# Second attention's score products on all 128 partitions, with the first batch's maxima moved into the last rounds of the first attention

**Profiler page.** How to read it: one execution, slowest core, us unless ns; L and a number is a source line. 1 busy time by engine, 2 the same in 40 slices (tenths; PEclk the granted TensorE clock), 3 DMA queues, 4 the chain that set the end, 5 groups by cost and what they waited for, 6 DMA issues and landing times.

```text
span 759.2 us, 9999 instructions
## 1 busy us (share of the span) xinstructions
PE 640.0 (84%) x3206; PEld 306.3 (40%) x3206; DVE 400.4 (53%) x949; ACT 264.0 (35%) x389; POOL 116.8 (15%) x174
## 2 busy tenths in 40 slices
PE   3779888986742899999999999997634799999988
PEld 1455655664430133333333333224522444444446
DVE  1677876664751966656565665201668922222223
ACT  1331443332300055554555545553201432222211
POOL 1631433123422000000000000001320200000021
PEclk9889999998965555555555555555556999999999
DMA  7252324440113211111111111210000002211101
GB/s 260 82 213 80 117 87 121 141 141 22 49 58 85 47 28 29 28 29 43 42 29 27 28 28 29 78 42 0 1 0 0 0 1 71 105 58 58 58 1 56
DMA packets 31013, 45.05 MB, mean 59 GB/s; under 512 B 3064, under 2 KB 27264, under 8 KB 29824
## 3 DMA queue, kind: packets, MB, share of 16 engines
q1 hardware_dynamic: 30256, 40.76, 17.1%
q10 hardware_dynamic: 720, 3.83, 1.4%
HBM read 35.26 MB, written 9.12 MB: 58 GB/s over the span
## 4 chain that ended last, share of the span: by engine, by line
PE 53%; issue 22%; DVE 15%; DMA 3%; ACT 2%; POOL 2%; SPq 1%; DVEq 0%; POOLq 0%; ACTq 0%
PE PS L1689 17%; PE PS L1654 8%; PE PS L1474 6%; PE PS L1674 6%; PE PS L1439 4%; PE PS L1699 2%; DVE low L1200 2%; PE PS L1901 2%; DMA high<-in_mask_head_dram 2%; DVE high L975 2%; ACT low L708 1%; PE PS L1459 1%; PE PS L1816 1%; PE PS L1519 1%; SPq L447 1%
## 5 line engine op out<-in xcount | busy, mean ns | idle before, releaser
L1200 DVE TENSOR_REDUCE low<-PS 128x1 f32<-128x400 f32 x256 | 132.2, 566 | 77.4 <-PE PS L1654 77.3
L810 ACT ACTIVATE high<-PS 100x1024 f32<-100x1024 f32 x128 | 127.2, 1023 | 82.2 <-PE PS L1674 82.1
L1689 PE MATMUL PS<-high 100*32 100x256 f32 x1024 | 137.3, 633 | 0.9 <-ACT low L800 0.6
L1654 PE MATMUL PS<-high 49*128 49x400 bf16 x256 | 119.9, 522 | 14.7 <-DMA high<-mask_rows 12.6
L1674 PE MATMUL PS<-high 52*128 52x256 bf16 x512 | 111.3, 410 | 1.0 <-DMA high<-low 1.0
L1654 PEld LDWEIGHTS PS<-high 49*128 49x128 bf16 x256 | 29.9, 118 | 112.6 <-DVE low L1200 76.0
L1383 DVE TENSOR_TENSOR high<-PS,high 128x512 f32<-128x512 f32 x40 | 27.7, 692 | 77.2 <-PE PS L1860 77.2
L1439 PE MATMUL PS<-low 128*128 128x512 f32 (+1 forms) x128 | 55.2, 579 | 7.2 <-DVE flag L1077 5.8
L1474 PE MATMUL PS<-low 128*128 128x256 f32 (+1 forms) x208 | 55.5, 427 | 0.9 <-issue 0.9
L1689 PEld LDWEIGHTS PS<-high 100*32 100x32 f32 x1024 | 26.7, 140 | 54.6 <-issue 47.5
L873 ACT ACTIVATE high<-PS 128x512 f32<-128x512 f32 x40 | 23.9, 597 | 69.3 <-PE PS L1856 69.2
(11 more groups left out here) (209 smaller groups left out, 752.8 us busy)
## 6 DMA issues: line engine op xcount, KB each, us to landing
low<-in_experts_dram SPq DMA_DIRECT2D x8, 1080.0 KB, 5.0
low<-in_ctx_tiles_dram SPq DMA_DIRECT2D x8, 832.0 KB, 5.7
low<-in_ctx_cols_dram SPq DMA_DIRECT2D x8, 800.5 KB, 5.6
high<-k_parts SPq DMA_DIRECT2D x32, 150.0 KB
high<-q_parts SPq DMA_DIRECT2D x32, 96.0 KB
high<-in_mask_head_dram ACTq DMA_DIRECT2D x1, 2400.0 KB, 12.9
k_parts<-high SPq DMA_DIRECT2D x8, 300.0 KB, 5.5
k_parts<-high SPq DMA_DIRECT2D x8, 200.0 KB, 5.3
```

Source lines behind the costliest of these rows:

```text
L810: nc.scalar.activation(probs8[0:TP, h % 8, :], ST[h % 2][0:TP, :], ACT.Exp).then_inc(P_ready, 1)
L1200: nc.vector.tensor_reduce(nm[p][:, at:at + 1], ring.bank(k)[:, 0:TAIL], AX.X, ALU.max, negate=True).then_inc(ring_drained, 1)
L1654: nc.tensor.matmul(claim(ring)[:, 0:TAIL], qaug[p][64 * r:64 * r + RM, pair, 128 * q:128 * q + 128], kaug[p][64 * r:64 * r + RM, pair, :], ...
L1689: last = nc.tensor.matmul(PV[32 * j:32 * j + 32, :], vaug[p][:, t, h, :], probs8[0:TP, slot, at:at + S], start=t == 0, stop=t == 3)
```

**Old kernel.**

| what | value |
|---|---|
| time, median of 3 runs | 760.06 us (757.04 to 760.48) |
| the profiled execution | 760.97 us, its span 759.2 us |
| TensorE busy | 640.0 us (84%), 3206 matmuls |
| VectorE, ScalarE, GpSimd busy | 400.4, 264.0, 116.8 us |
| `scoresT` (L1674), 52 rows by 256 columns, x512 | 111.3 us busy, mean 410 ns |
| `scores2` (L1654), 49 rows by 400 columns, x256 | 119.9 us busy, mean 522 ns |
| `weigh` (L1689), 100 rows by 256 columns fp32, x1024 | 137.3 us busy, mean 633 ns |
| exponential (L810), x128 | 127.2 us busy, mean 1023 ns |
| maximum (L1200), x256 | 132.2 us busy, mean 566 ns |
| granted clock, 40 to 210 us (first attention) | 0.92, TensorE busy 140.22 of 170 us |
| granted clock, 210 to 238 us (last rounds) | 0.62, TensorE busy 10.13 of 28 us |
| granted clock, 300 to 400 us (second attention) | 0.50, TensorE busy 100.00 of 100 us |
| granted clock, 620 to 760 us (experts) | 0.98, TensorE busy 132.67 of 140 us |

**Computes.**

```
def _L1_xattn_ref(q, k, v, mask, w_q, b_q, w_k, b_k, w_v, b_v, w_o, b_o):
    qh = _split_heads(q @ w_q + b_q)          # 16 heads of 8
    kh = _split_heads(k @ w_k + b_k)
    vh = _split_heads(v @ w_v + b_v)
    scores = einsum('bhqd,bhkd->bhqk', qh, kh) / sqrt(8)
    scores = where(mask, -1e9, scores)
    attn = softmax(scores, axis=-1)
    out = einsum('bhqk,bhkd->bhqd', attn, vh)
    return merge_heads(out) @ w_o + b_o

x = x + tanh(g_xattn[0]) * _L0_xattn_ref(_layernorm(x), ctx_1024, ...)   # first attention, one head
x = x + tanh(g_ffn[0]) * _L0_ffn_ref(_layernorm(x), ...)                 # 8-bit rows, ternary weights
x = x + tanh(g_xattn[1]) * _L1_xattn_ref(_layernorm(x), ctx_1024, ...)   # second attention
x = x + tanh(g_ffn[1]) * _L1_ffn_ref(_layernorm(x), ...)                 # 8 experts, top 2
```

**Patch.** Queries get a layout of their own for each head of a pair: two copies of the 128 rows, in the one the rows of the second head are zero, in the other those of the first. So a product runs over all 128 (for the maxima 125) partitions with both heads' keys, and the zeros take the other head out. Each `scoresT` is two products of 512 columns where it was four of 256, and each maximum's product reads 125 rows where it read 49. The parts of the maxima have moved to rows 125 to 127, and take three DMAs a batch where it was six. GpSimd zero-fills the queries once, in the early rounds, and fills the values' constants there too.

The loads of batches 0 and 1 are issued ahead of the last rounds, and the ramp's units (a product and its maximum) stand between the stages of the last rounds on TensorE and VectorE, with the rest behind the last one. The flag that tells whether the mask has the expected form is set within round 7.

```
-            qaug = [two.take([128, HP, S], bf16) for p in range(2)]
+            qaug = [two.take([128, HP, 2, S], bf16) for p in range(2)]
...
+            def blank_queries(p):
+                order.link(nc.gpsimd.memset(qaug_words[p], ONES))
+                nc.gpsimd.affine_select(out=qaug_sides[p][:, :, 0, :], in_=qaug_sides[p][:, :, 0, :], compare_op=ALU.is_ge, fill=0.0,
+                                        base=RM - 1, pattern=[[0, HP], [0, S // 2]], channel_multiplier=-1)
...
             for b in range(1, 5):
                 round_(b, b % 2)
+                if b in (1, 2):
+                    blank_queries(b - 1)
...
             def load_max(n, p):
                 sp.wait_ge(nm_ready, n + 1)
-                for r in range(2):
-                    for c in range(3):
-                        row = 64 * r + RM + c
-                        sp.dma_start(qaug[p][row:row + 1, :, :], nmpart[p][HP * r:HP * r + HP, c, :]).then_inc(nm_loaded[p], 16)
+                for c in range(3):
+                    row = RN + c
+                    sp.dma_start(qaug[p][row:row + 1, :, :, :].rearrange("p h r s -> p (h r) s"),
+                                 nmpart[p][:, c, :]).then_inc(nm_loaded[p], 16)
...
-                    nc.tensor.matmul(claim(ring)[:, 0:TAIL], qaug[p][64 * r:64 * r + RM, pair, 128 * q:128 * q + 128],
-                                     kaug[p][64 * r:64 * r + RM, pair, :], start=True, stop=True).then_inc(ring_filled, 1)
+                    nc.tensor.matmul(claim(ring)[:, 0:TAIL], qaug[p][0:RN, pair, r, 128 * q:128 * q + 128],
+                                     kaug[p][0:RN, pair, :], start=True, stop=True).then_inc(ring_filled, 1)
...
                     for n in range(2):
                         key = pair * TAIL + TP * (2 * (h % 2) + n)
-                        for r in range(2):
-                            rows = slice(64 * r, 64 * r + RA)
-                            last = nc.tensor.matmul(ST[h % 2][:, 512 * r + S * n:512 * r + S * n + S], kflat[p][rows, key:key + LW],
-                                                    qaug[p][rows, pair, :], start=True, stop=True)
+                        last = nc.tensor.matmul(ST[h % 2][:, 2 * S * n:2 * S * n + 2 * S], kflat[p][:, key:key + LW],
+                                                qaug[p][:, pair, :, :].rearrange("p r s -> p (r s)"), start=True, stop=True)
...
-            pe.wait_ge(flag_ready, 1)
-            for b in range(B - 1, B + 3):
-                round_(b, b % 2)
+            round_(B - 1, 1)
...
+            queries(B - 3)
+            pe.wait_ge(consts2_ready, 6)
+            transposes(B - 1, 1, B, 0)
+            units(2)
+            quantised_T(B - 2)
+            product(B - 1, 1, 0, KT // 2)
+            units(1)
+            linear(B - 2)
+            product(B - 1, 1, KT // 2, KT)
+            units(2)
+            back_O(B - 1)
...
+            queries(B - 1)
+            units(QT * H - 17)
+            maxT(ramp, 0)
+            for u in range(EARLY):
+                scores2(ramp, 1, 1, u)
...
-                ramp = Ring(-1, 1)
-                for u in range(QT * H):
-                    scores2(ramp, 0, 0, u)
-                maxT(ramp, 0)
-                for u in range(EARLY):
-                    scores2(ramp, 1, 1, u)
```

More of the change, by code:

```diff
@@ L72, in build @@
     RM = RS + 1
-    RA = RM + 3
+    RN = 125
     HP = H // 2
@@ L140, in take @@
                 return v
-        low, high = sb("low", [128, 14400]), sb("high", [128, 29000])
+        low, high = sb("low", [128, 14400]), sb("high", [128, 29200])
         one = Carver(low)
@@ L167, in build @@
         probs8 = two.take([128, 8, 4 * S])
+        vaug = [two.take([TP, 4, H, 32]) for p in range(2)]
         two.at = max(two.at, at_mask + (NT * (T0 - 1) + 3) // 4 + (NT * (TAIL + 1) + 3) // 4 + NT * TAIL // 2 + 8)
@@ L170, in build @@
         kaug = [k[:, 0:HP * TAIL].rearrange("p (h k) -> p h k", h=HP) for k in kflat]
-        qaug = [two.take([128, HP, S], bf16) for p in range(2)]
+        qaug = [two.take([128, HP, 2, S], bf16) for p in range(2)]
         kaug_words = [k.bitcast(fp32) for k in kflat]
-        qaug_words = [q.rearrange("p h s -> p (h s)").bitcast(fp32) for q in qaug]
-        vaug = [two.take([TP, 4, H, 32]) for p in range(2)]
+        qaug_words = [q.rearrange("p h r s -> p (h r s)").bitcast(fp32) for q in qaug]
+        qaug_sides = [w.rearrange("p (h r s) -> p h r s", h=HP, r=2) for w in qaug_words]
         vall = two.take([TP, B, 4 * D])
@@ L344, in __init__ @@
                 if isinstance(b, int):
-                    self.base = (0 if b < 0 else RAMP if b == 0 else RAMP + (QT * H + 3) * b - 2 if b < B - 1 else
+                    self.base = (RAMP if b == 0 else RAMP + (QT * H + 3) * b - 2 if b < B - 1 else
                                  RAMP + (QT * H + 3) * (B - 1) - 2 - EARLY)
@@ L356, in bank, with behind, __init__, take @@
                 return RING[(k + self.off) % 3]
+            def behind(self, k):
+                return 1 if k < 2 else 2
+        class Ramp:
+            def __init__(self):
+                self.k = 0
+            def take(self):
+                self.k += 1
+                return self.k - 1, self.k - 1
+            def bank(self, k):
+                return bank[k % 3] if k <= QT * H else bank[(k - QT * H - 1) % 2]
+            def behind(self, k):
+                return 2 if k <= QT * H + 2 else 1
         def two_before(e, c):
@@ L394, in of_parts, with round_ @@
                 return t[b, :, :, :] if isinstance(b, int) else t[ds(b, 1), :, :, :].rearrange("a c g k -> (a c) g k")
-            def round_(b, p, cur, prev, prev2, tiles, cols):
+            def round_(b, p, cur, prev, prev3, tiles, cols):
                 if tiles:
@@ L399, in round_ @@
                     load_tiles(b + 1, 1 - p)
-                if prev2:
-                    save_queries(b - 2, p)
+                if prev3:
+                    save_queries(b - 3, 1 - p)
                 if cols:
@@ L406, in round_, with load_aug, load_max @@
                     save_keys(b, p)
+            def load_aug(m, p, c):
+                pairs, loaded = slice(4 * c, 4 * c + 4), aug_loaded[c][p]
+                row = maskrow_dram[m:m + 1, :] if isinstance(m, int) else maskrow_dram[ds(m, 1), :]
+                for r in range(2):
+                    lo = 64 * r
+                    sp.dma_start(qaug[p][lo:lo + RS, pairs, r, :],
+                                 of_parts(q_dram, m).rearrange("(h r d) g q -> r (d g) h q", d=DH, r=2)[r, :, pairs, :]).then_inc(loaded, 16)
+                    sp.dma_start(kaug[p][lo:lo + RS, pairs, :],
+                                 of_parts(k_dram, m).rearrange("(h r d) g q -> r (d g) h q", d=DH, r=2)[r, :, pairs, :]).then_inc(loaded, 16)
+                    sp.dma_start(kaug[p][lo + RS:lo + RM, pairs, :],
+                                 row.unsqueeze(1).to_broadcast([1, HP // 2, TAIL])).then_inc(loaded, 16)
+            def load_max(n, p):
+                sp.wait_ge(nm_ready, n + 1)
+                for c in range(3):
+                    row = RN + c
+                    sp.dma_start(qaug[p][row:row + 1, :, :, :].rearrange("p h r s -> p (h r) s"),
+                                 nmpart[p][:, c, :]).then_inc(nm_loaded[p], 16)
             load_cols(0, 0)
@@ L416, in _ @@
             sp.dma_start(maskrow_dram, maskrow[:, :]).then_inc(maskrow_saved, 16)
-            with sp.Fori(1, B // 2 - 1) as i:
+            round_(2, 0, True, True, False, True, True)
+            round_(3, 1, True, True, True, True, True)
+            with sp.Fori(2, B // 2 - 1) as i:
                 for p in range(2):
                     round_(2 * i + p, p, True, True, True, True, True)
+            sp.wait_ge(maskrow_saved, 16)
+            sp.wait_ge(consts2_ready, 6)
+            for p in range(2):
+                sp.wait_ge(k_saved[p], 48)
+                sp.wait_ge(q_saved[p], 48)
+                load_aug(p, p, 0)
+                load_aug(p, p, 1)
             round_(B - 2, 0, True, True, True, True, False)
             round_(B - 1, 1, True, True, True, False, False)
-            save_queries(B - 2, 0)
-            save_queries(B - 1, 1)
-            sp.wait_ge(maskrow_saved, 16)
+            for b in range(B - 3, B):
+                save_queries(b, b % 2)
+            load_max(0, 0)
             for p in range(2):
@@ L427, in _ @@
                 sp.wait_ge(q_saved[p], 48 * (B // 2))
-            def load_aug(m, p, c):
-                pairs, loaded = slice(4 * c, 4 * c + 4), aug_loaded[c][p]
-                row = maskrow_dram[m:m + 1, :] if isinstance(m, int) else maskrow_dram[ds(m, 1), :]
-                for r in range(2):
[L434 to L443, removed]
-                for r in range(2):
-                    for c in range(3):
-                        row = 64 * r + RM + c
-                        sp.dma_start(qaug[p][row:row + 1, :, :], nmpart[p][HP * r:HP * r + HP, c, :]).then_inc(nm_loaded[p], 16)
```

(144 more changed lines are left out.)

**Estimate beforehand.** The prediction took TensorE at its 1.2 GHz clock to set the pace of the second attention. From 760 us it took 62 for the steps and 18 for the ramp, and added 2 for zero-filling: about 682 us, range 655 to 735.

**After the run.** Faster: a run takes 8.5% less time than it did.

| | before | after |
|---|---|---|
| time, median | 758.55 us (4 runs, 753.08 to 760.48) | 693.7 us (4 runs, 689.91 to 695.82) |
| ratio, 95% interval | | 0.915 (0.9086 to 0.9215) |
| profiled span | 759.2 us | 691.8 us |
| TensorE busy | 640.0 us | 572.4 us |
| granted clock, mean over the span | 0.734 | 0.908 |

The profiled execution of the kernel before (760.97 us) is among its slowest: of ten later executions eight had spans of 748.2 to 755.3 us, 4 to 11 us less than its 759.2, with mean clocks of 0.751 to 0.777.

The account below looks back on a forecast made before the run.

Parts of the forecast that it names:

- The array was only partly in use, and score products over its full height lift the clock: Second attention: TensorE, never short of work, runs at 1.2 GHz; full-height products were expected to lift it to 2.4 GHz.
- That it takes the change's layout: Second attention: full-height products, giving up the pairing of `scoresT`, were expected to lift the clock; chance of slower 0.21.
- A step of 1.4 us and 62 us saved: Second attention: 1.27 us at 2.4 GHz, 1.4 with waits, against 1.89; 128 steps save 0.49 us each, about 62 us.
- The ramp, 18 us: Last query projection to first `scoresT`: save 12 us of waiting and some 8 of maxima, less 2 for delayed rounds.
- Zero-filling on GpSimd, 1 or 2 us: Early rounds: zero-filling on GpSimd may cost 1 or 2 us; the sum counts 2.

**Why the prediction was right about the time, and where one step of it failed.**

The prediction was 682 us with a range of 655 to 735; the time is 693.7 us, 0.915 of before. The main cause of the gain is TensorE's clock: in the steps of the second attention it went from 0.50 to 0.99, and they take 196.3 us where they took 254.6, 58 of the 67 us that the profiled span lost.

- **The array was only partly in use, and score products over its full height lift the clock: right in this kernel.** The prediction takes this from what differs between the stages before, and the rows there do not single out the height: the first attention's products on 128 rows are for the most part fp32 as well, while the score products, on 49 and 52 rows, are bf16. The runs single it out. With the same columns, types, instructions and ramp but 64 rows in one half of the array (49 for the maxima's products), the clock stayed at 0.50 for 298 us, where the changed kernel has 0.99, and the kernel took 805.3 us. With `scoresT`, the products that ScalarE exponentiates, at full height and those for the maxima on 49 rows the clock was 1.00. The engine was busy 249.5 of 251 us before, at 0.50, so a busy engine alone does not get the fast clock here. No view tells what sets the clock; the runs show which forms of the steps had which clock.
- **That it takes the change's layout: too narrow.** The prediction knew one way to the fast clock, products over the full height at the price of the pairing. But two products side by side on 64 rows each, as before the change but for 12 more rows, lift the clock for part of the time: 0.80 on the average of the steps, and 718.7 us with no other edit to the kernel before (0.951 of it). With the new ramp and 64 rows a half one execution took 706.6 us, so the zero-filled layout with its doubled columns was worth 13 us over that form and not the whole gain. Two halves of 52 rows were at 0.50 throughout in the profile before; with the new ramp the profiled execution was at 0.69, and two executions took 716 and 747 us. What makes the clock rise at one moment and not at another in these paired forms stays open. The three profiles in which it goes up and down show this much. Each of the eight falls comes at the end of a wait of TensorE for a load, of 1.15 to 2.78 us, or within 2.4 us after it, while other waits, of up to 1.83 us, passed without a fall; the longest such wait in the changed kernel's steps is 0.6 us. Ten of the eleven rises come within 4 us after a batch's transposes, which are products on all 128 rows: at the slow clock they were followed by a rise in 8 of 8 batches with 64 rows a half, in 2 of 4 with 52 rows and the new ramp, and in none of 7 in the profile before. No run here varied the transposes or the waits alone.
- **A step of 1.4 us and 62 us saved: 1.45 us and 58 us.** The arithmetic, two products for maxima, two of 512 columns and the values' product at half the time, gave 1.27 us and left 0.13 us for waits; 0.18 us was needed. Most of it lies behind the second product for a maximum, 0.26 us from its start to the values' product where half of its 0.33 would be 0.17, and in the values' product, 0.57 us to the next one where half of its 1.02 would be 0.51.
- **The ramp, 18 us: 17.8 us.** From round 7's second score product to the first `scoresT` it is 57.6 us where it was 75.4. The forecast was 20 us less behind the last query projection, for the wait of 12.6 us and a part of the maxima, and 2 us more in the last rounds: behind that projection 16.5 us pass where 36.2 did, and the last rounds take 1.9 us longer.
- **Zero-filling on GpSimd, 1 or 2 us: the step that failed.** It cost about 10 us. With the fill of the queries put ahead of the first round the kernel took 683.3 us, and round 7's second score product stood at 192.5 us and not at 203.1. The prediction gave no row for its 1 or 2 us, and none for what VectorE does meanwhile. VectorE's operations on two elements, 0.48 and 0.17 us before, lasted 2.22 and 0.94 us while the fill ran, each ending with one of GpSimd's. They lie on the chain of the round: behind them TensorE waits 4.9 us where it waited 0.9, its clock is 0.55 in the 6 us after that where it was 1.00 before the change, and the next product, 12 matmuls, takes 5.46 us where it took 2.83. Why they wait no row tells: the three `tensor_scalar` operations end within 0.02 us of GpSimd's, at 61.40, 62.57 and 63.62 us, and the reciprocal between them kept its 0.17 us.

With that term at 10 us the prediction's sum would have been about 690 us, 4 us off the measured time. That this comes so close is in part luck, as two things that the sum leaves out work against each other: the values' fill and the slow clock behind such waits delay the early rounds further, to 14.9 us in all at round 6, and TensorE's wait of 5.8 us for the mask's flag ahead of round 7 went away.

**What to carry to other kernels.**

Read the granted clock beside the busy share of each stage: a stage with TensorE at 100% and the clock at 0.50 has up to a factor of two in it (0.427 us for a product of 512 columns here where it is 0.22 at 1.00) that no saved column shows, and filling the array's rows, even with zeros or ones, may be worth more than the columns it costs; test with a one-line edit of the row range first where the added rows hold nothing that does harm, as that alone gave 37 us here. A fill that is moved to an "idle" GpSimd has to be placed where VectorE is idle too, since its small operations waited for whole GpSimd instructions here, and lasted up to 2.22 us for 0.48. Do not mix products of half and full height in a tight loop without need: each change came with 0.1 us here.

**What was not expected of the hardware.**

- The clock level of a saturated TensorE differed with the rows in use: 0.50 with 64 rows in one half, 0.69 to 0.80 on the average with two halves of 52 or 64 rows under way (0.50 with 52 in the profile before), 0.99 with the 128-row products of the changed kernel and 1.00 with those of `scoresT` alone.
- Two executions of the same kernel with 52 rows a half and the new ramp were 31 us apart (716.4 and 747.4 us, mean clock 0.809 and 0.755), while two with 64 rows a half and the old ramp were 0.3 us apart, with a clock that goes up and down too in the profiled one.
- A VectorE operation on 128 x 2 elements lasted 2.22 us beside a GpSimd fill that lasted 1.81 us.
